# Spectral application in two halves of the output channels with five chunks each, by hand-placed SBUF

## The diff under test

The application runs over the 64 lower and then the 64 upper output channels. Each half has five chunks of 20 quads (the last 18), an even and an odd set each, so 20 sets instead of 16; a making step covers 3 channels of up to 160 columns, five PSUM banks take the steps, and each set is applied in five pieces of 8 matmuls with 256 columns. The rows of results are regrouped into six chunks of 16 quads and one small set of single quads for the inverse (28 instead of 32 pairings). SBUF is laid out by explicit offsets. The filters are split and reloaded, and the matrices of the lower half loaded, by the end of the distance stage; the matrices of the upper half, the convolution's weights, the gate's and the IDFT matrix are loaded while the application runs. The forward stage issues its DFT load first.

```diff
@@ -41,16 +41,29 @@
 MP = C * C // SLOTS
 PIECES = 4
 PIECE = MP // PIECES
+HALVES = 2
+EH = C // HALVES
 PIECE_J = PER_GROUP // PIECES
 MATRIX_STEPS = 7
 QUAD = 4
-CHUNK_QUADS = (13, 12, 12, 12, 13, 12, 12, 12)
-CHUNKS = len(CHUNK_QUADS)
-ROW_GROUPS = (0, 1, 2, 3), (4, 5), (6,), (7,)
-FMAX = QUAD * max(CHUNK_QUADS)
-YB = 4
 UC = 2 * 3 * B * 2 * QUAD
 YR = 2 * B * 2 * QUAD
+
+
+CHUNK_QUADS = (16, 16, 16, 16, 17, 17)
+CHUNKS = len(CHUNK_QUADS)
+FMAX = QUAD * max(CHUNK_QUADS)
+YB = 5
+SINGLES = (4, 5)
+ROW_SETS = CHUNKS + 1
+
+
+SPANS = (20, 20, 20, 20, 18)
+NS = len(SPANS)
+PAIRS = HALVES * NS
+SMAX = QUAD * max(SPANS)
+UNITS = 4 * CHUNKS
+DONE_AFTER = ((0,), (1,), (2,), (3, 4), (5, 6))
 
 
 E, HID, O = 64, 512, 128
...
+def quads_of(n, y):
+
+    if n < NS - 1:
+        return range(GROUPS * y, GROUPS * (y + 1))
+    return range(GROUPS * y + 1, GROUPS * (y + 1) + 1) if y < YB - 1 else (0, SPANS[n] - 1)
+
...
+HATS_AT = (IMAGE_STEP + 1, IMAGE_STEP + 4, IMAGE_STEP + 7)
...
+def load_matrices(eng, dram, mat, mat_in, h):
+    per = SLOTS // HALVES
+    for odd in range(2):
+        for s in range(SLOTS):
+            eng.dma_start(mat[s:128:SLOTS, odd].rearrange("k (q e) d -> k q (e d)", q=per),
+                          dram["mat_parts"][h * per:(h + 1) * per, :, MAT_PART[s], odd].rearrange("q k c -> k q c")).then_inc(mat_in[odd], 16)
...
+                    sp.wait_ge(hats_cut, 3)
+                    sp.dma_start(dram["hat_parts"], hpart[:]).then_inc(hats_stored, 16)
+                    sp.wait_ge(hats_stored, 16)
+                    parts = dram["hat_parts"].rearrange("(g r) h f -> h r g f", r=RG)
+                    for s in range(SLOTS):
+                        sp.dma_start(hats[s:128:SLOTS].rearrange("k a (h f) -> k (a h) f", h=2), parts[HAT_PART[s], 0:K_F]).then_inc(hats_in, 16)
+            sp.wait_ge(set_free, BOX_DONE)
             sp.wait_ge(parts_stored, 16 * PIECES)
+            sp.wait_ge(hats_in, 16 * SLOTS)
+            load_matrices(sp, dram, mat, mat_in, 0)
...
                 if n == IMAGE_STEP + 1:
                     act.wait_ge(image_ok, 1)
+                    act.activation(hpart[:, 0], hat[:], ACT.Copy).then_inc(hats_cut, 1)
+                if n in HATS_AT[1:]:
+                    act.wait_ge(hats_left, HATS_AT.index(n))
+                    act.activation(hpart[:, HATS_AT.index(n)], hat[:], ACT.Copy).then_inc(hats_cut, 1)
...
+                if n - 2 in HATS_AT[:2]:
+                    dve.wait_ge(hats_cut, HATS_AT.index(n - 2) + 1)
+                    dve.tensor_tensor(hat[:], hat[:], hpart[:, HATS_AT.index(n - 2)], ALU.subtract).then_inc(hats_left, 1)
...
         @block.sync
         def _(sp):
+            sp.dma_start(dft[:], dram["dft"]).then_inc(dft_in, 16)
             sp.dma_start(mu[:], dram["mu"]).then_inc(mu_in, 16)
-            sp.dma_start(dft[:], dram["dft"]).then_inc(dft_in, 16)
-            for s in range(SLOTS // 2):
-                load_matrices(sp, 0, s)
-            for s in range(SLOTS // 2):
-                load_matrices(sp, 1, s)
-                load_matrices(sp, 1, s + SLOTS // 2)
             sp.wait_ge(re_ok, 2 * B)
             sp.wait_ge(im_ok, 2 * B)
-            for n in range(2, CHUNKS):
-                sp.dma_start(dram["utab"][n, :, 0:CHUNK_QUADS[n]], chunk_table(tab, n)).then_inc(tab_out, 16)
+            for n in range(NS):
+                sp.dma_start(kept_table(dram, n), tab[:, span_start(n):span_start(n) + SPANS[n]]).then_inc(tab_out, 16)
...
-            for s in range(SLOTS // 2, SLOTS):
-                load_matrices(act, 0, s)
-            act.activation(hpart[:, 0], hat, ACT.Copy).then_inc(hats_cut, 1)
             norm.act_squares(act)
-            for part in range(1, 3):
-                act.wait_ge(hats_left, part)
-                act.activation(hpart[:, part], hat, ACT.Copy).then_inc(hats_cut, 1)
...
+def stored(i):
+    return 16 * QUAD * (i + 1)
+def load_rows(eng, dram, ys, i, rows_in):
+    h, n = divmod(i, NS)
+    units, singles = kept_rows(dram, h)
+    half = slice(h * EH, (h + 1) * EH)
+    for s in DONE_AFTER[n]:
+        if s < CHUNKS:
+            rows = units[4 * s:4 * s + 4].rearrange("u f (g w r) e -> r (u f g) w e", g=GROUPS, r=2)
+        else:
+            rows = singles.rearrange("f (g w r) e -> r (f g) w e", g=len(SINGLES), r=2)
+        count = rows_used(s) // 2
+        for r in range(2):
+            eng.dma_start(ys[r * count:(r + 1) * count, s, :, half], rows[r]).then_inc(rows_in[s], 16)
+IDFT_LOADS = 3 + 2 * len(SINGLES)
...
+    EQ = 3
+    NQ = -(-EH // EQ)
+    GB = 5
+    RUNS = (5, 5, 4, 4, 4)
+    RESULT_AT = (10, 19)
+    STRETCHES = (((0, 0), (1, 0)), ((0, 1), (1, 1)), ((2, 0), (3, 0)), ((2, 1), (3, 1)), ((4, 0), (4, 1)))
+    SETS = 2 * PAIRS
...
+            load_matrices(sp, dram, mat[1], mat_in[1], 1)
+            for dst, name in zip(gate, ("gate_w", "gate_b")):
+                sp.dma_start(dst, dram[name]).then_inc(gate_in, 16)
+            sp.wait_ge(tab_out, 16 * NS)
+            sp.dma_start(w[:], dram["w_conv"]).then_inc(w_in, 16)
+            sp.dma_start(bias[:], dram["b_conv"]).then_inc(w_in, 16)
+            for i in range(PAIRS):
+                sp.wait_ge(y_act, 2 * i + 1)
+                store_rows(sp, dram, yc, i, 0, y_out[0])
+                sp.wait_ge(y_dve, i + 1)
+                store_rows(sp, dram, yc, i, 1, y_out[1])
+                sp.wait_ge(y_act, 2 * i + 2)
+                store_rows(sp, dram, yc, i, 2, y_out[2])
+                if i + 2 < PAIRS:
+                    n = (i + 2) % NS
+                    sp.wait_ge(applied, 2 * i + 2)
+                    sp.dma_start(uc[:, i % 2, 0:SPANS[n]], kept_table(dram, n)).then_inc(uc_in[i % 2], 16)
+                if i == NS:
+                    sp.wait_ge(g_made, NS * 2 * NQ)
+                    load_inverse(sp, dram, idft, idft_in)
+                if i:
+                    for bank in range(3):
+                        sp.wait_ge(y_out[bank], stored(i - 1))
+                    load_rows(sp, dram, ys, i - 1, rows_in)
...
+                for y, ri in STRETCHES[p]:
+                    at = y % 2 * QUAD * EH
+                    for g, quad in enumerate(quads_of(n, y)):
+                        f = ri * nf + QUAD * quad
+                        mm = pe.matmul(yp[RG * g:RG * (g + 1), y // 2, at:at + QUAD * EH],
+                                       table[:, quad, ri, YR // 2 * odd:YR // 2 * odd + YR],
+                                       matrices[:, :, f:f + QUAD],
+                                       start=(odd == 0 and ri == 0 and y % 2 == 0), stop=(odd == 1 and ri == 1),
+                                       skip_group_check=True)
...
-                            apply(s, *piece)
+                q = 0
+                for p, run in enumerate(RUNS):
+                    for q in range(q, q + run):
+                        if s + 1 < SETS:
+                            make(s + 1, q)
+                    q += 1
+                    apply(s, p)
...
-            sp.wait_ge(late_out, 16 * QUAD * len(banks_of(last - 1)))
-            load_rows(sp, dram, ys, last - 1, rows_in[2])
-            for y, quads in banks_of(last):
-                store_rows(sp, dram, yc_last, last, y, quads, last_out)
-            sp.wait_ge(last_out, 16 * QUAD * len(banks_of(last)))
-            load_rows(sp, dram, ys, last, rows_in[3])
-            sp.dma_start(w[:], dram["w_conv"]).then_inc(w_in, 16)
-            sp.dma_start(bias[:], dram["b_conv"]).then_inc(w_in, 16)
-            for dst, name in zip(gate, ("gate_w", "gate_b")):
-                sp.dma_start(dst, dram[name]).then_inc(gate_in, 16)
+            for bank in range(3):
+                sp.wait_ge(y_out[bank], stored(PAIRS - 1))
+            load_rows(sp, dram, ys, PAIRS - 1, rows_in)
             load_experts(sp, dram, w1a, w1_in, range(W1_PARTS[0] // W1_STEP))
-            sp.wait_ge(inv_ok, 2 * B)
             load_experts(sp, dram, w1b, w1_in, range(W1_PARTS[0] // W1_STEP, W1_LOADS), W1_PARTS[0] // W1_STEP)
...
+            pe.wait_ge(idft_in, 16 * IDFT_LOADS)
+            for s in range(CHUNKS - 1):
+                pe.wait_ge(rows_in[s], 16 * 2 * HALVES)
+                for k in range(B):
+                    for p in range(2):
+                        back(k, p, s, s == 0, False)
+            for s in (CHUNKS - 1, CHUNKS):
+                pe.wait_ge(rows_in[s], 16 * 2 * HALVES)
+            for k in range(B):
+                for p in range(2):
+                    back(k, p, CHUNKS - 1, False, False)
+                    back(k, p, CHUNKS, False, True).then_inc(inv_ok, 1)
...
```

More of the change, by code:

```diff
@@ L293, in layer0_distance @@
[L293 to L302, removed]
@@ new lines, in layer0_distance @@
+        over = m.at("over", [128, PER_GROUP, TAPS, GROUPS], AT_R1 + 25088)
+        phi = m.at("phi", [PT, 2, PN, RG], AT_R1 + 29696)
+        signed_sum = m.at("signed_sum", [128, C], AT_R1 + 30720)
+        edge_sum = m.at("edge_sum", [RG, C], AT_R1 + 31232)
```

(141 more changed lines are left out.)

352 lines of the change are left out of this document (116 added, 236 removed).

## What the kernel has to compute

```python
# x: (16, 128, 28, 28)
# --- layer 0 ---
x = x + L1_distance_conv(_ln_c(x), L0_conv_W)            # 3x3, sums of |w - patch|
t = _to_tokens(x)                                        # (16, 784, 128)
t = t + L0_ffn(_ln_t(t))
x = _from_tokens(t, x)
# --- layer 1 ---
x = x + conv3x3(_ln_c(x), L1_conv_weights) + bias
t = _to_tokens(x)
t = t + routed_experts(_ln_t(t))                         # 64 experts, 8 tokens of each image per expert
x = _from_tokens(t, x)

# L0_ffn, for each of 4 options i (a prefix of the tokens each), weighted by a gate:
U_plus  = irfft(Vf[None, :, :, None] * Uf_p[:, :, None, :])     # Vf: 16 spectral filters
U_minus = irfft(Vf[None, :, :, None] * Uf_m[:, :, None, :]) * sgn
out = einsum('btkd,k,kde->bte', U_plus, s, Mpp) + einsum('btkd,k,kde->bte', U_minus, s, Mpm)
out = out + sum over 3 lags of einsum('btd,de->bte', shifted u, M_u[i])
```

## The kernel as it stood

| what | value |
|---|---|
| time, median of 3 (lowest, highest) | 1145.81 us (1143.94, 1146.1) |
| the profiled execution's own time | 1144.64 us |
| its span, slowest of 8 cores | 1142.8 us |
| TensorE matmul busy | 1087.1 us (95%) |
| VectorE / ScalarE busy | 902.1 us (79%) / 866.2 us (76%) |
| matrix matmuls, L959 | x2048, 112.2 us busy |
| application matmuls, L988 | two groups of x544, 56.6 and 55.1 us busy |
| VectorE evictions, L1020, mostly 128x384 | 2 groups of x128, mean 561 ns |
| DMA moved | 78.04 MB, 68 GB/s over the span |

### Profiler output for the unedited kernel

The page is one execution under the profiler, slowest core; times in us unless marked ns, Lnnn a source line. Parts: engine busy times, 40 slices in busy tenths (PEclk is TensorE's granted clock), DMA queues, the critical chain, the costliest instruction groups (busy, mean ns, idle before and its releaser), DMA issues. The chain is left out here.

```text
span 1142.8 us, 28572 instructions; the slowest of 8 cores (1136.6 to 1142.8 us)
## 1 busy us (share of the span) xinstructions
PE 1087.1 (95%) x12897; PEld 593.7 (52%) x12897; DVE 902.1 (79%) x1113; ACT 866.2 (76%) x837; POOL 17.6 (2%) x124
## 2 busy tenths in 40 slices
PE   6999999999999999999999999959999999989896
PEld 4554556554554553545654545535655555545542
DVE  6999999899999999999999999734766666603311
ACT  5999999999999999999999999813656655500210
POOL 1000000000000000000000000000000000200010
PEclk8999999999999999999999999989999999989998
DMA  6000004000003100002200000099111101269996
GB/s 172 2 23 23 2 1 103 2 1 2 2 2 69 35 1 2 2 2 48 56 2 1 2 2 29 2 252 270 41 31 32 36 27 50 52 141 343 342 320 207
DMA packets 27139, 78.04 MB, mean 68 GB/s; under 512 B 4094, under 2 KB 13248, under 8 KB 24920
## 3 DMA queue, kind: packets, MB, share of 16 engines
q1 hardware_dynamic: 24922, 72.21, 21.7%
q10 hardware_dynamic: 1648, 3.20, 1.1%
q0 software_dynamic: 448, 0.80, 0.3%
HBM read 66.75 MB, written 9.44 MB: 67 GB/s over the span
## 5 line engine op out<-in xcount | busy, mean ns | idle before, releaser
L647 PE MATMUL a_acc<-a_diff,a_selectors 128*32 128x378 f32 (+3 forms) x8704 | 697.9, 480 | 15.3 <-ACT a_diff L421 9.5
L421 ACT ACTIVATE a_diff<-s_fp,a_neg 128x1512 f32<-128x1512 f32 (+2 forms) x388 | 550.9, 2458 | 6.4 <-PE a_acc L647 6.3
L647 PEld LDWEIGHTS a_acc<-a_diff,a_selectors 128*32 128x32 f32 x8704 | 371.8, 110 | 339.3 <-issue 206.6
L556 DVE TENSOR_SCALAR a_diff<-a_z,a_w 128x1458 f32<-128x1458 f32 (+2 forms) x532 | 493.8, 994 | 9.9 <-PE a_acc L647 9.0
L421 ACT ACTIVATE a_diff<-a_z,a_neg 128x1512 f32<-128x1512 f32 (+2 forms) x104 | 150.7, 1545 | 6.0 <-DVE a_z L266 4.2
L959 PEld LDWEIGHTS bm_gp<-h_hats,k_mat 128*128 128x128 bf16 x2048 | 92.6, 97 | 77.1 <-ACT h_gf L1052 37.5
L568 DVE SCALAR_TENSOR_TENSOR a_diff<-a_z,a_w,a_diff 128x1512 f32<-128x1512 f32 x64 | 114.5, 1789 | 0.7
L959 PE MATMUL bm_gp<-h_hats,k_mat 128*128 128x96 bf16 (+1 forms) x2048 | 112.2, 206 | 1.6 <-PEq L665 1.5
L1052 ACT ACTIVATE bm_gf<-bm_gp 128x384 f32<-128x384 f32 (+1 forms) x128 | 58.1, 496 | 46.7 <-PE bm_gp L959 46.5
L1020 DVE COPY h_gf<-bm_gp 128x384 f32<-128x384 f32 (+1 forms) x128 | 66.5, 561 | 32.8 <-PE bm_gp L959 32.6
L1020 DVE COPY bm_gf<-bm_gp 128x384 f32<-128x384 f32 (+1 forms) x128 | 66.8, 561 | 29.2 <-PE bm_gp L959 29.1
(11 more groups left out here) (227 smaller groups left out, 437.6 us busy)
## 6 DMA issues: line engine op xcount, KB each, us to landing
k_w1a<-in_w SPq DMA_DIRECT2D x10, 2048.0 KB, 21.2
a_cand<-in_mat SPq DMA_DIRECT2D x4, 2048.0 KB, 17.3
k_mat<-in_w SPq DMA_DIRECT2D x4, 2048.0 KB, 46.3
k_mat<-scratch_mat_parts SPq DMA_DIRECT2D x12, 512.0 KB, 30.4
scratch_mat_parts<-a_mpart SPq DMA_DIRECT2D x4, 768.0 KB, 7.3
scratch_utab<-h_gf SPq DMA_DIRECT2D x5, 576.0 KB, 10.4
bm_uc<-scratch_utab SPq DMA_DIRECT2D x5, 576.0 KB, 4.3
k_mat<-in_idft SPq DMA_DIRECT2D x2, 1274.0 KB
```

What stands on the lines that cost most here:

```text
L421: act.activation(placed(n, g, t), image(t, source), ACT.Relu, bias=neg[:, t.j, t.tap, g:g + 1]).then_inc(act_tile, 1)
L556: dve.tensor_scalar(placed(n, g, t), image(t), scalar, None, ALU.max).then_inc(dve_tile, 1)
L647: mm = pe.matmul(to, selectors[:, t.j * PER_GROUP:(t.j + 1) * PER_GROUP], at, start=(n == 0), stop=(n == STEPS - 1), skip_group_check=True)
```

## A guess before measuring

TensorE was taken to bound all three stretches touched: 1145.8 - 10 (forward stage) + 1 (filter splitting) - 7 (application) - 3 (tail) = about 1127 us, between 1116 and 1136 us; faster by over 0.2% was given 0.91.

## On the chip

The kernel needs nearly the same time, 0.36% more.

| | before | changed |
|---|---|---|
| median (lowest, highest) | 1144.63 us (1142.61, 1146.1) | 1149.02 us (1147.43, 1295.95) |
| ratio to the kernel before | | 1.0036, 95% interval 1.0024 to 1.0048 |
| the profiled execution's own time | 1144.64 us | 1147.43 us |
| its spans, over the cores | 1136.6 to 1142.8 us | 1126.1 to 1145.6 us |
| mean granted clock, over the cores | 0.982 to 0.986 | 0.960 to 0.986 |

The kernel became 0.4% slower where 1.6% faster was forecast.

A forecast was written before the change was run, and what follows sets the result against it.

The forecast's parts named there:

- Forward stage, "about 10 us off": Forward stage: issuing the DFT load first removes its 6.68 us wait and most of 3.4 us behind it, about 10 us off.
- Filter splitting moved into the distance stage, "about 1 us back": Distance stage: its engines are full, so the filter splitting moved there costs about 1 us.
- Application, 7 us off: Application: same columns of work, pieces fall from about 132 to 100, 32 x 0.3 us, of which 7 us are counted.
- the evictions of larger steps fit beside the matmuls: Application: VectorE's evictions grow to at most 0.70 us; eleven per engine, 7.7 us, fit in a set of about 10 us.
- the rival of about 1178 us: Application: evictions do not overlap, 12.7 us per 10 us set, adding 51 us; slower by over 0.2% was given 0.06.
- Tail, 3 us off: Tail: 28 instead of 32 inverse pairings save about 3 us; SyncE's row loads replace a wait of about equal length.
- The sum: Whole kernel: 1145.8 - 10 + 1 - 7 - 3 = about 1127 us.
- The 3 MB that leave the tail's traffic: Tail: about 3 us off although 3 MB leave its traffic; last expert weights still cannot be requested before the experts start.

## Review

### Why the prediction was wrong

The forecast was 1127 us for 1145.8 us; measured were 1149.02 us and a ratio of 1.0036. The main cause is the granted clock of the tail. In the profiled execution four of eight cores restarted at half clock, were back at full clock for 1 to 5 us, fell to 0.81 of full speed during the inverse matmuls and never had full clock again; they ended at 1138 to 1146 us. The four at full clock ended at 1126 to 1132 us. Over six of the seven executions the two kinds of core have median spans of 1142.6 and 1126.6 us: 16 us, more than the 11 us that the kernel gained where all its cores kept full clock. The kernel's time is that of its slowest core, and in every execution of that measurement some core was low.

That this is the cause and not a term of the work is shown by running the changed kernel again. In a later measurement on one chip it had clocks of 0.980 or more on every core and took 1134.0 us, a ratio of 0.9897. In another, on a different chip, 60 of 72 core spans were low and the ratio was 1.0033, while the kernel before had no low span in 21 executions there. The low clock takes this kernel, and then not everywhere: whether it is the chip or the hour that differs, the runs do not tell apart.

What in the kernel sets it off is settled only in part. On the chip with the low spans, spare matmuls in the idle 9.5 us ahead of the inverse stage brought the low spans to 20 of 64, and requesting the expert weights only behind the inverse matmuls brought them to 18 of 72. Each helps, and neither the long idleness nor the stream is needed: one core went to 0.81 after idling for no more than 1.75 us, another with 0 GB/s moving. A restart at half clock is not ruled out, as the first core's neighbour, which fell too, had one. The inverse matmuls themselves, 128 rows wide where they were 96 or 104, are a suspect and were not tried apart; against them speaks that the convolution of the kernel before has the same width and ran at full clock. What sets off the low clock stays open.

The Trainium skill, page "TensorE: Matmul & The Clock Gate", section "Seeing it yourself", names a peak-current limiter as a third state beside the two levels and gives it as 13/16, which is 0.8125. The level in the trace agrees: 0.81. The page has it taking a whole die; here it took pairs of neighbouring cores, as cores 0 and 1 but not 2 and 3, and the traces decide.

The steps one by one:

- Forward stage, "about 10 us off", because the wait for the DFT matrix would go: it held on core 3, where the wait fell from 6.68 to 1.21 us, the matmuls behind it from 14.09 to 10.77 us and the stage from 54.7 to 44.9 us. But that core had the longest stage before. Other cores still wait up to 3.86 us for the matrix, and by the medians of the eight cores the stage fell by 7 us, from 53.7 to 46.7 us.
- Filter splitting moved into the distance stage, "about 1 us back": it did not show. By the medians of the eight cores the forward stage begins at 742.7 us in both kernels.
- Application, 7 us off: 8.8 us on core 3, from 207.4 to 198.6 us, and 8.4 us by the medians. The mechanism was fewer alternations between making and applying; no run varied it alone, but the making matmuls, with the same columns in fewer records, were busy for 104.9 us on core 3 instead of 112.2 us. That the evictions of larger steps fit beside the matmuls held as well, so the rival of about 1178 us did not come.
- Tail, 3 us off, for 28 instead of 32 pairings in the inverse: this step failed even at full clock, with 3.1 us more on core 3. SyncE's stores and reloads ahead of the block's end were taken as about as long as the old wait for the inverse matrix, 4.60 us. They keep TensorE idle for 9.49 us. With that traffic moved behind the block's end the kernel took 1132.1 us, little less than the 1134.0 us of the changed kernel at full clock (on another chip), since six of eight cores then came to half clock behind a wait of 1.95 to 3.59 us for the last rows; the two that kept full clock ended at 1115.8 and 1119.1 us.
- The sum took every term at the clock of before. That is the step that turned the sign. With it true, as on the chip with 1134.0 us, the kernel is 1.0% faster where 1.6% was forecast. By the medians of the eight cores, of the profiled execution there against that of the kernel before, the tail missed by 5 us (138.4 us against 136.2 us, where 3 us less were forecast) and the forward stage by 3 us, and the application gave 2 us more than forecast.
- The 3 MB that leave the tail's traffic were given no worth. They let the expert weights be requested 2.6 us behind the first inverse matmul, where it was 14.9 us before. How early that stream starts counts: with the weights requested only behind the inverse matmuls, the kernel took 1138 to 1145 us where all its cores were at full clock, against 1134.0 us (on another chip), a ratio of 0.9965 against 0.9897. With them requested 10.2 us behind the first inverse matmul it took 1133.07 us on the chip of the 1134.0 us, so a delay of 7.6 us cost nothing that can be measured.

### What to carry to other kernels

Read the clock of every core, not only of the slowest: two groups of cores whose spans differ by 16 us at different clocks say that the work is fine and the clock is not. This change lost in two measurements what it won in a third, on a different chip, so time a change on more than one chip and run the changed kernel itself beside every variant; three variants looked like cures here until the changed kernel itself ran at full clock on another chip. And count the instructions that a DMA-issuing engine still has to send before a block can close: some fifteen issues behind the last matmul made TensorE idle for 9.5 us.

### What the runs showed of the hardware

- A third level of TensorE's clock, 0.81, which sets in on pairs of neighbouring cores during the inverse matmuls, always from 1.00, and is not followed by 1.00 again in the some 135 us to the end. Within it a core still falls to 0.50 at times, and not only when idle: core 6 of the changed kernel was at 0.50 from 1017 to 1027 us with matmuls busy for 10.00 us of 10.
- It differs from chip to chip (or from hour to hour, as each chip was used once): on one chip no core of the changed kernel showed it in four executions, on another 60 of 72 core spans did. With the kernel before no core showed it in 44 executions on three chips.
- The distance stage keeps TensorE busy for 98% of 710 us on all eight cores, with 32-column weights, and its mean granted clock was 1.00 in every profiled execution; the low clock came only in the tail.
- A wait of 3.58 us can cost more than itself: 16 inverse records then took 12.87 us at 0.50, where a core that had waited 2.17 us and kept 1.00 took 6.87 us for the same 16. The clock stayed at 0.50 for 17 us there, with matmuls busy throughout; behind the 9.49 us gap it was back at 1.00 after 6 us of matmuls.
